# Third feed-forward layer: low-rank products per expert between the chunks, in two row groups, with the weights in four loads

## The chip, the cores and the metric

The program runs on one core of one Trainium2 chip. The metric is the device time of one execution in microseconds (us), the median of several runs. Lower is better. The core has five engines that run side by side and meet at semaphores: TensorE (PE in the profile; PEld is its weight load), VectorE (DVE), ScalarE (ACT), GpSimd (POOL) and SyncE (SP), which here issues the transfers between DRAM and the on-chip memory. TensorE writes into PSUM, eight banks of 512 float32 columns on 128 partitions; the other data are in SBUF.

## What is computed

The program is a stack of four attention layers and four feed-forward layers over 1024 tokens of width 256, each added to the residual after a layer norm. The change is in the third feed-forward layer, a mixture of eight experts of which each token takes two. Every weight of it has a low-rank part (rank 16) with factor 2:

```python
gate_delta = SCALING * (gate_lora_B @ gate_lora_A)
router_logits = xf @ gate_weight.T + xf @ gate_delta.T
probs = softmax(router_logits);  routing_weights, selected = top_k(probs, 2)
gup = einsum('th,eho->teo', xf, gate_up_proj)
gup = gup + SCALING * einsum('ter,eor->teo', einsum('th,erh->ter', xf, gup_lora_A), gup_lora_B)
gates, h = split(gup, 2);  h = silu(gates) * h
out = einsum('tei,eih->teh', h, down_proj)
out = out + SCALING * einsum('ter,ehr->teh', einsum('tei,eri->ter', h, down_lora_A), down_lora_B)
```

The kernel computes all experts for all tokens and weighs each expert's output by the token's gate, which is zero for experts not selected.

## The kernel before

One function, `ffn`, builds all four feed-forward layers; in the third one (`folded` is true) it does not multiply by the low-rank matrices per token, but folds them into the weights first: for each expert TensorE forms the product of the two low-rank factors, and VectorE adds twice that product to the weight in place.

The layer is one block: the layers before and after it end and begin at barriers. Each engine runs its own list of instructions in the order in which the code writes them; there is no scheduler, and semaphores alone hold the lists together.

The order of the layer is this.

- SP issues four loads, one after another (L889): `RW` (router weight), `GL` (the router's low-rank factors), `LO` (the low-rank factors of all experts, on 16 partitions) and `WE` (the weights of all eight experts, 3072 KB). All four add to one semaphore, `small`.
- VectorE does the layer norm, TensorE transposes the normed input (`xt_tensor`, L139, into PSUM banks 0 to 3), and ScalarE and VectorE split it into a high part `XTH` and a low part `XTL` (L147, L155).
- TensorE waits for all four loads and then forms the low-rank products of the eight experts one after another (L1087 and L1089): for expert e two products of 128x256 for the two input halves of gate-up into one bank and one of 128x256 for down into the next, alternating between banks 4, 5 and 6, 7. Each operand is float32, and the profile shows each such product as two passes. VectorE adds them to `WE` (`fold_vector`, L996, two instructions an expert). TensorE's product for the expert after next waits until VectorE has read the banks.
- TensorE forms the router's low-rank product from `GL` (L1094), VectorE adds it to `RW` and splits it, TensorE computes the logits (48 small matmuls of `RWH`, `RWL` with `XTH`, `XTL`, in bank 7), and VectorE and ScalarE do softmax, top-2 and the gates `G`.
- ScalarE rounds the first two experts' weights to `WH` and `DH` (`split_high`, L944 and L945, which wait for the folds of all eight experts), and GpSimd computes the rests `WL` and `DL` (L919, L920).
- Then come 16 chunks: expert n // 2, half n % 2 of the tokens. TensorE runs `gate_up(n + 1)` (12 matmuls of 512 columns) and then `down(n)` (12 matmuls of 256 columns, into banks 4, 5 for even n and 6, 7 for odd n). VectorE runs `product(n + 1)` (HF, L1038, and, when ScalarE has made HH, HL, L1041) and then `add(n)` (four instructions of L1054, which add the weighed output to the residual `X`). ScalarE runs the activation (SIG) and HH, and between odd chunks `split_high` of a later expert; GpSimd follows with `split_low`. The semaphores `down`, `acc`, `h` and `hl` keep the banks apart.

Of the kernel before, what the change touches and what calls it, by code (L numbers as in the profile page):

```python
# [19 lines left out]
ALU = mybir.AluOpType  # L20
AX = mybir.AxisListType

P = 128
T = 1024
NT = T // P
D = 256
# [452 lines left out]
def rot_attention(nc, c, A, name, q):  # L479
# [59 lines left out]
    with nc.Block(name) as block:  # L539
# [173 lines left out]
        def _(pe):  # L713
# [84 lines left out]
            "lg lmax lsub lexp lsum lrec lpr ltop ltops lrep lsel gsum grec gate fold foldw lora small sentinel "  # L798
            "gt half gturn gtd gb gbd")


def ffn(nc, c, A, name, f):
# [38 lines left out]
    if folded:  # L841
        WE = A.take("WE", [P, C, GU + D])
        LO = A.take("LO", [F2_R, C, 3 * D + P])
        GL = A.take("GL", [F2_R, D + E])
# [39 lines left out]
    with nc.Block(name) as block:  # L884
        @block.sync
        def _(sp):
            give_credit(sp, [s.h])
            for dst, a in small:
                sp.dma_start(dst, a).then_inc(s.small, 16)  # L889
            sp.wait_ge(s.small, 16 * n_small)  # L890
            if not folded:
# [40 lines left out]
        def _(act):  # L932
            def split_high(b, e, done):

                if folded:
                    act.wait_ge(s.foldw, 2 * C)
                elif f.quant:
                    act.wait_ge(s.deq, 2 * (e + 1))
                else:
                    act.wait_ge((s.raw0, s.raw1)[b], 32 * done[1])  # L940
                if done[0] is not None:
                    act.wait_ge(s.down, done[0])
                a, d = src(b, e)
                nc.scalar.activation(WH[b][:, :], a, ACT.Copy).then_inc(s.wh, 1)  # L944
                nc.scalar.activation(DH[b][0:I, :], d, ACT.Copy).then_inc(s.wh, 1)  # L945
# [42 lines left out]

        def fold_vector(dve):

            dve.wait_ge(s.small, 16 * n_small)
            for e in range(C):
                dve.wait_ge(s.fold, e + 1)
                b = 4 + 2 * (e % 2)
                for r, (lo, n) in enumerate(((0, GU), (GU, D))):
                    nc.vector.scalar_tensor_tensor(out=WE[:, e, lo:lo + n], in0=c.PS[:, b + r, 0:n], scalar=LORA_SCALE,  # L996
                                                   in1=WE[:, e, lo:lo + n], op0=ALU.mult, op1=ALU.add).then_inc(s.foldw, 1)

        @block.vector
        def _(dve):  # L1000
# [19 lines left out]
            if folded:  # L1020
                fold_vector(dve)
            if f.router:
# [55 lines left out]
        def _(pe):  # L1078
            xt_tensor(pe, nc, c, s)
            if folded:  # L1080
                pe.wait_ge(s.small, 16 * n_small)
                for e in range(C):
                    if e >= 2:
                        pe.wait_ge(s.foldw, 2 * (e - 1))
                    b = 4 + 2 * (e % 2)
                    for k in range(KT):
                        nc.tensor.matmul(c.PS[:, b, k * D:(k + 1) * D], LO[:, e, k * P:(k + 1) * P], LO[:, e, D:2 * D],  # L1087
                                         start=True, stop=True)
                    nc.tensor.matmul(c.PS[:, b + 1, 0:D], LO[:, e, 2 * D:2 * D + P], LO[:, e, 2 * D + P:3 * D + P],  # L1089
                                     start=True, stop=True).then_inc(s.fold, 1)  # L1090
# [44 lines left out]
            def down(n, k):  # L1135
                b, hf = (k // 2) % 2, k % 2
                if f.unrolled:
# [1504 lines left out]
def program(nc, a, out, stages=8):  # L2642
# [44 lines left out]
    if stages >= 6:  # L2687
        scalar, vector = softmax_router(True, True)
        ffn(nc, c, A, "f2", ffn_cfg(
            I=F2_I, C=F2_E, E=F2_E, K=F2_K, lora=True, router=True, router_scalar=scalar, router_vector=vector,  # L2690
            gate_incs=1, out=store(6), stored=stored,
            small=lambda b: [(b.RW[:, :, :], a["f2_r"]), (b.GL[:, :], a["f2_gl"]), (b.LO[:, :, :], a["f2_lo"]),
                             (b.WE[:, 0:F2_E, :], a["f2_w"])]))
    if stages >= 7:
# [40 lines left out]
def layout(x):  # L2735
# [22 lines left out]
    def filled(w, value):  # L2758
# [34 lines left out]
    r = lambda w: w.transpose(1, 0, 2)  # L2793
    a["f2_lo"] = np.concatenate([r(x["L2_ffn_gup_lora_A"]), t(x["L2_ffn_gup_lora_B"]),
                                 r(x["L2_ffn_down_lora_A"]), t(x["L2_ffn_down_lora_B"])], 2)
    a["f2_gl"] = np.concatenate([x["L2_ffn_gate_lora_A"], x["L2_ffn_gate_lora_B"].T], 1)
# [40 lines left out]
```

## Time and profile before

| what | value |
|---|---|
| time, median of 3 runs (lowest, highest) | 2655.2 us (2654.8, 2657.67) |
| the profiled execution, its own time | 2653.64 us |
| its span, first to last instruction | 2651.7 us |
| mean granted TensorE clock | 0.962 of full |
| busy share PE / PEld / DVE / ACT / POOL | 92% / 74% / 64% / 49% / 18% |

The profile is of one execution. Its times count from the first instruction. The third feed-forward layer lies between 2115 and 2241 us. The granted clock is the share of full speed that TensorE had: 1.00 is 2.4 GHz and 0.50 is 1.2 GHz. TensorE's busy time is of little use alone, since it is high in stages that run at half clock and in ones that run at full clock; the stages have to be read one by one, with the start times of the instructions.

### The profile page before, as it was taken

To read this page: it belongs to the slowest core of one execution; us is meant where nothing else is said; L and a number is where in the kernel's file an instruction comes from. 1 tells how busy PE (TensorE), PEld (TensorE's weight loads), DVE (VectorE), ACT (ScalarE), POOL (GpSimd) and SP (SyncE) were. 2 spreads that over 40 slices of the span, in tenths; PEclk is the share of its full clock that TensorE was granted. 3 is DMA by queue.
4 is the path that set the end of the run, shared out by engine and by line. 5 is a ranking of instruction groups with operands and counts; after the bars stand their busy time and mean duration, and the time that the engine had idled before them with its cause. 6 is when DMAs were issued, how large, how long until landed. Compare 5 with 4: busy or idle time off the path is not lost. (4 is left out here: it accounts for less than half of the span.)

```text
span 2651.7 us, 46516 instructions
## 1 busy us (share of the span) xinstructions
PE 2432.4 (92%) x16640; PEld 1965.2 (74%) x16640; DVE 1702.0 (64%) x3366; ACT 1295.3 (49%) x2660; POOL 472.7 (18%) x622
## 2 busy tenths in 40 slices
PE   6999999999999987999999999799997888899799
PEld 5978888797888876666666665688886677666587
DVE  6666665666656667666666665566765547677567
ACT  3544545445454434565555665243435223477543
POOL 2011010111101013212221210122222202321021
PEclk9999999999999988999999999799998869899899
DMA  2000000000000011110000000111101010001011
GB/s 63 17 5 16 4 20 16 4 16 4 16 4 0 1 50 43 27 27 19 19 21 23 21 17 1 31 47 47 47 30 24 10 47 14 20 21 38 21 39 44
DMA packets 37874, 61.98 MB, mean 23 GB/s; under 512 B 9280, under 2 KB 19600, under 8 KB 36560
## 3 DMA queue, kind: packets, MB, share of 16 engines
q1 hardware_dynamic: 37728, 60.03, 7.9%
q8 instruction: 92, 1.51, 0.2%
q14 instruction: 54, 0.44, 0.1%
HBM read 45.99 MB, written 1.05 MB: 18 GB/s over the span
## 5 line engine op out<-in xcount | busy, mean ns | idle before, releaser
L376 DVE TENSOR_REDUCE negmax<-PS 128x1 f32<-128x1024 f32 x128 | 156.7, 1225 | 205.8 <-PE PS L272 205.8
L163 PE MATMUL PS<-XTH,WH 128*128 128x512 f32 x624 | 253.4, 406 | 20.1 <-DVE QTL L690 11.5
L356 ACT ACTIVATE PTH<-PS 128x512 fp32r<-128x512 f32 x256 | 139.1, 596 | 248.4 <-PE PS L289 248.4
L163 PE MATMUL PS<-XTL,WH 128*128 128x512 f32 x624 | 250.4, 401 | 0.0
L163 PE MATMUL PS<-XTH,WL 128*128 128x512 f32 x624 | 250.0, 401 | 0.0
L1991 DVE COPY PT<-PS 128x512 f32<-128x512 f32 (+3 forms) x176 | 93.9, 534 | 217.6 <-PE PS L2071 216.6
L1054 DVE SCALAR_TENSOR_TENSOR X<-PS,G,X 128x256 f32<-128x256 f32 x448 | 185.2, 476 | 2.9 <-PE PS L163 2.9
L952 ACT ACTIVATE HH<-HF 128x512 fp32r<-128x512 f32 x124 | 78.4, 632 | 197.2 <-DVE HF L1038 183.2
L388 DVE TENSOR_TENSOR PTL<-PS,PTH 128x512 fp32r<-128x512 f32 x256 | 163.8, 682 | 11.9 <-ACT PTH L356 11.9
L348 ACT ACTIVATE probs<-PS,negmax 128x1024 f32<-128x1024 f32 x128 | 143.2, 1119 | 46.0 <-DVE negmax L376 46.0
L2071 PE MATMUL PS<-ident,probs 128*128 128x128 f32 x1152 | 158.7, 274 | 1.8 <-ACT PT L1883 1.7
L163 PEld LDWEIGHTS PS<-XTH,WH 128*128 128x128 f32 x624 | 120.3, 193 | 49.1 <-DVE QTL L690 15.0
L303 PE MATMUL PS<-PTH,VH 128*128 128x256 f32 x512 | 150.5, 294 | 1.9 <-DVE X L419 1.9
L471 POOL TENSOR_TENSOR R<-TA,TB 128x128 f32<-128x128 f32 (+1 forms) x128 | 65.0, 507 | 479.8 <-DVE TB L465 479.8
L2122 PE MATMUL PS<-PT,V 128*64 128x512 f32 (+3 forms) x768 | 148.1, 500 | 0.1
L163 PE MATMUL PS<-DH,HH 128*128 128x256 f32 x496 | 141.4, 285 | 3.5 <-DVE HL L1041 3.5
L303 PE MATMUL PS<-PTH,VL 128*128 128x256 f32 x512 | 144.6, 282 | 0.0
L303 PE MATMUL PS<-PTL,VH 128*128 128x256 f32 x512 | 144.5, 282 | 0.0
L1041 DVE TENSOR_TENSOR HL<-HF,HH 128x512 fp32r<-128x512 f32 x124 | 85.9, 692 | 86.5 <-ACT HH L952 86.5
L163 PEld LDWEIGHTS PS<-XTH,WL 128*128 128x128 f32 x624 | 119.8, 192 | 28.2
L1900 ACT ACTIVATE probs<-PS,negmax 128x640 f32<-128x640 f32 (+3 forms) x128 | 122.1, 954 | 37.5 <-DVE negmax L1983 37.3
L163 PE MATMUL PS<-DL,HH 128*128 128x256 f32 x496 | 140.2, 283 | 0.0
(319 smaller groups left out, 7079.6 us busy)
## 6 DMA issues: line engine op xcount, KB each, us to landing
raw<-f_wgu SPq DMA_DIRECT2D x54, 256.0 KB, 2.6
raw<-a_w SPq DMA_DIRECT2D x8, 1024.0 KB, 4.8
rawd<-f_wd SPq DMA_DIRECT2D x54, 128.0 KB, 2.5
rawo<-a_wo SPq DMA_DIRECT2D x16, 256.0 KB, 2.6
CH<-QH SPq DMA_DIRECT2D x32, 128.0 KB, 2.3
CL<-QL SPq DMA_DIRECT2D x32, 128.0 KB, 2.3
raw<-a_w SPq DMA_DIRECT2D x8, 384.0 KB, 3.0
WE<-f_w SPq DMA_DIRECT2D x1, 3072.0 KB, 13.0
```

The lines of the kernel that those rows point to most:

```text
L163: mm = nc.tensor.matmul(out, a[la], b[rb], start=start and n == 0, stop=stop and n == len(parts) - 1)
L303: mm = nc.tensor.matmul(a, b, d, start=start, stop=stop)
L348: nc.scalar.activation(c.probs[:, n % RING, 0:p.keys[n]], unit_scores(c, p, n), ACT.Exp, bias=c.negmax[:, n % RING:n % RING + 1], accum_ou ...
L356: nc.scalar.activation(p.pt(p.units[n], j, nb), c.PS[:, T_BANK + m % 2, 0:nb * P] .rearrange("p (b q) -> p b q", q=P), ACT.Copy).then_inc( ...
L376: nc.vector.tensor_reduce(c.negmax[:, n % RING:n % RING + 1], unit_scores(c, p, n), AX.X, ALU.max, negate=True).then_inc(s.max, 1)
L388: nc.vector.tensor_tensor(p.ptl(p.units[n], j, nb), c.PS[:, T_BANK + m % 2, 0:nb * P] .rearrange("p (b q) -> p b q", q=P), p.pt(p.units[n] ...
L1041: nc.vector.tensor_tensor(HL[0:I, k % 2, :], HF[0:I, k % 2, :], HH[0:I, k % 2, :].bitcast(F32), ALU.subtract).then_inc(s.hl, 1)
L1054: nc.vector.scalar_tensor_tensor(out=c.X[:, t + j, :], in0=ps[:, j, :], scalar=g, in1=c.X[:, t + j, :], op0=ALU.mult, op1=ALU.add).then_in ...
L1900: nc.scalar.activation(probs_view(u), score_view(u), ACT.Exp, bias=negmax[:, u % 2, 0:1], accum_out=rsum[:, g % 4, p.head[u], tq:tq + 1]). ...
L1991: nc.vector.tensor_copy(PT[p.quad[u] % 2][:, h0:h1, k0:k1, (p.tile[u] % 4) * P:(p.tile[u] % 4 + 1) * P], c.PS[:, T_BANK_ + m % 2, 0:(h1 - ...
L2071: mm = nc.tensor.transpose(c.PS[:, T_BANK_ + m % 2, b * P:(b + 1) * P], probs_block(u, h, k), c.ident[:, :])
L2122: mm = nc.tensor.matmul(c.PS[64 * h:64 * h + 64, O_BANK_, cols], V[:, i % 3, k, :], PT[half_][:, h, k, cols], start=(k == 0), stop=(k == n ...
```

## The change

The change touches `ffn` for the folded layer, and the layout of its inputs.

- The weights come in four loads with a semaphore each (`we0` to `we3`): expert 0, expert 1, experts 2 to 4, experts 5 to 7. They are no longer part of `small`, and SP issues them after the small loads. The low-rank factors come in two loads: on partitions 0 to 15 the first input half of gate-up and down, on partitions 32 to 47 the second input half, with a second copy of the factor that both halves share. Together the two hold 576 KB, where the one load before held 448 KB.
- Fold of one expert: the products for the two input halves are read from different partitions (rows 0 to 15 and 32 to 47 of TensorE's array) and go to two different banks. VectorE's add for gate-up reads both banks with one instruction, and down takes one more, as before.
- Only experts 0 and 1 are folded ahead of the router. The fold of expert e, from 2 to 7, goes into chunk n = 2(e - 2): on TensorE between `gate_up(n + 1)` and `down(n)`, with a wait until `add(n - 1)` is done, since it uses banks 6 and 7; on VectorE after `add(n)`. On TensorE `down(n + 1)`, which writes banks 6 and 7, waits until VectorE has added the fold.
- ScalarE's `split_high` of expert e waits for the folds up to e, no longer for all.

```diff
@@ SP
+            if folded:
+                for sem, e, n in ((s.we0, 0, 1), (s.we1, 1, 1), (s.we2, 2, 3), (s.we3, 5, 3)):
+                    sp.dma_start(WE[:, e:e + n, :], f.wgu[:, e:e + n, :]).then_inc(sem, 16)
...
@@ ACT, split_high
-                    act.wait_ge(s.foldw, 2 * C)
+                    act.wait_ge(s.foldw, 2 * (e + 1))
@@ DVE
+        def fold_vector(dve, e):
+            dve.wait_ge((s.we0, s.we1, s.we2, s.we2, s.we2, s.we3, s.we3, s.we3)[e], 16)
+            dve.wait_ge(s.fold, e + 1)
+            b = 4 if e == 0 else 6
+            nc.vector.scalar_tensor_tensor(out=WE[:, e, 0:GU].rearrange("p (k n) -> p k n", k=KT), in0=c.PS[:, b:b + 2, 0:D],
+                                           scalar=LORA_SCALE, in1=WE[:, e, 0:GU].rearrange("p (k n) -> p k n", k=KT),
+                                           op0=ALU.mult, op1=ALU.add).then_inc(s.foldw, 1)
+            nc.vector.scalar_tensor_tensor(out=WE[:, e, GU:GU + D], in0=c.PS[:, b, D:2 * D], scalar=LORA_SCALE,
+                                           in1=WE[:, e, GU:GU + D], op0=ALU.mult, op1=ALU.add).then_inc(s.foldw, 1)
...
-                fold_vector(dve)
+                for e in range(2):
+                    fold_vector(dve, e)
...
                     add(4 * i + k, k, 2 * i + k // 2)
+                    if folded and k % 2 == 0 and more:
+                        fold_vector(dve, 2 * i + k // 2 + 2)
@@ PE
+            def fold(e):
+                b = 4 if e == 0 else 6
+                for k in range(KT):
+                    rows = slice(k * PAD, k * PAD + F2_R)
+                    nc.tensor.matmul(c.PS[:, b + k, 0:D], LO[rows, e, 0:P], LO[rows, e, P:P + D], start=True, stop=True)
+                nc.tensor.matmul(c.PS[:, b, D:2 * D], LO[0:F2_R, e, P + D:2 * P + D], LO[0:F2_R, e, 2 * P + D:3 * D],
+                                 start=True, stop=True).then_inc(s.fold, 1)
...
-                for e in range(C):
-                    if e >= 2:
-                        pe.wait_ge(s.foldw, 2 * (e - 1))
...
-                pe.wait_ge(s.foldw, 2 * (C - 1))
+                for e in range(2):
+                    fold(e)
+                pe.wait_ge(s.foldw, 2)
@@ PE, down(n)
+                    if folded and n % 2 == 0 and n // 2 + 2 < C:
+                        pe.wait_ge(s.gate, f.gate_incs)
+                        pe.wait_ge(s.acc, CREDIT + per_unit * (n + 1))
+                        fold(n // 2 + 2)
+                    if folded and n % 2 == 1 and n // 2 + 2 < C:
+                        pe.wait_ge(s.foldw, 2 * (n // 2 + 3))
                 pe.wait_ge(s.hl, n + 1)
```

On TensorE, ahead of the router, before the change (`LO` are the low-rank factors, `GL` those of the router; the rows that follow are the logits). The pairs of rows on `LO` are one expert each; there are eight:

```order
4404 L139 MATMUL PS<-ident_53,XN_50 128x128 x16
4405 L1087 MATMUL PS<-LO_16597 128x256 x2
4406 L1089 MATMUL PS<-LO_16597 128x256
4407 L1087 MATMUL PS<-LO_16597 128x256 x2
4408 L1089 MATMUL PS<-LO_16597 128x256
4409 L1087 MATMUL PS<-LO_16597 128x256 x2
...
4420 L1089 MATMUL PS<-LO_16597 128x256
4421 L1094 MATMUL PS<-GL_16598 128x8 x2
4422 L163 MATMUL PS<-RWH_16583,XTH_51 128x8
```

The same place after the change:

```order
4404 L139 MATMUL PS<-ident_53,XN_50 128x128 x16
4405 L1095 MATMUL PS<-LO_16597 128x256 x2
4406 L1096 MATMUL PS<-LO_16597 128x256
4407 L1095 MATMUL PS<-LO_16597 128x256 x2
4408 L1096 MATMUL PS<-LO_16597 128x256
4409 L1105 MATMUL PS<-GL_16598 128x8 x2
4410 L163 MATMUL PS<-RWH_16583,XTH_51 128x8
```

Two of the eight pairs are left ahead of the logits. On TensorE after the change, at the first chunk: the end of `gate_up(1)`, the fold of expert 2, the start of `down(0)`; the same stands at chunks 2, 4, 6, 8 and 10:

```order
4480 L163 MATMUL PS<-XTL_52,WH_160_16569 128x512
4481 L163 MATMUL PS<-XTH_51,WL_162_16571 128x512
4482 L1095 MATMUL PS<-LO_16597 128x256 x2
4483 L1096 MATMUL PS<-LO_16597 128x256
4484 L163 MATMUL PS<-DH_164_16573,HH_16579 128x256
4485 L163 MATMUL PS<-DL_166_16575,HH_16579 128x256
```

Before, `down` followed `gate_up` there directly. On VectorE after the change, the same chunk: `product(1)`, `add(0)`, the fold of expert 2, `product(2)`:

```order
1384 L1046 TENSOR_TENSOR HF_16578<-PS,SIG_16577 128x512 [waits f0_sig,f0_gu]
1385 L1049 TENSOR_TENSOR HL_16580<-HF_16578,HH_16579 128x512 [waits f0_hh]
1386 L1062 SCALAR_TENSOR_TENSOR X_49<-PS,G_16594,X_49 128x256 [waits f0_acc,f0_down]
1387 L1062 SCALAR_TENSOR_TENSOR X_49<-PS,G_16594,X_49 128x256 x3
1388 L1000 SCALAR_TENSOR_TENSOR WE_16596<-PS,WE_16596 128x512 [waits f0_fold,f0_we2]
1389 L1003 SCALAR_TENSOR_TENSOR WE_16596<-PS,WE_16596 128x256
1390 L1046 TENSOR_TENSOR HF_16578<-PS,SIG_16577 128x512 [waits f0_sig,f0_gu]
```

The two instructions of the fold stand between `add` and the next `product`, and they wait for TensorE's fold and for the load of their expert.

## Rows read from the trace of the kernel before

**Rows 1.** Windows of the layer: stretch, us, busy per engine (instructions), granted clock, DMA.
```profile
2125.30:2128.60 3.30, 0.05 (x1) 0.00 (x0) 1.24 (x2) 1.88 (x2) 0.00 (x0) 1.00 1.02 439
...
2130.60:2153.20 22.60, 21.50 (x52) 16.86 (x53) 8.63 (x20) 0.00 (x0) 0.00 (x0) 0.50 0.00 0
2153.20:2163.60 10.40, 10.38 (x48) 10.31 (x48) 0.00 (x0) 0.00 (x0) 0.00 (x0) 0.50 0.01 2
...
2167.30:2173.00 5.70, 5.69 (x13) 4.51 (x14) 2.06 (x5) 0.66 (x2) 1.88 (x2) 0.50 0.00 0
2173.00:2236.30 63.30, 63.30 (x360) 55.36 (x358) 43.33 (x87) 24.53 (x43) 11.96 (x12) 1.00 0.00 1
```

**Rows 2.** Timeline ahead of the chunks: start, us, engine, line, operation [idle before].
```profile
2117.12 0.42 SPq L889 DMA_DIRECT2D LO<-f_lo  x1
...
2121.67 3.67 PE L139 MATMUL PS<-ident,XN 128*128 128x128 f32 x16 [6.64 <-DVE XN L124]
...
2126.01 0.69 DVE L155 TENSOR_TENSOR XTL<-PS,XTH 128x512 fp32r<-128x512 f32 x1 [0.16 <-ACT XTH L147]
...
2130.66 2.07 PE L1087 MATMUL PS<-LO 16*128 16x256 f32 x4 [5.31 <-DMA WE<-f_w]
...
2133.38 1.91 PE L1087 MATMUL PS<-LO 16*128 16x256 f32 x4
...
2135.94 1.91 PE L1087 MATMUL PS<-LO 16*128 16x256 f32 x4
...
2151.54 1.02 DVE L996 SCALAR_TENSOR_TENSOR WE<-PS,WE 128x512 f32<-128x512 f32 x2 [1.54 <-PE PS L1089]
...
2153.22 0.35 PE L163 MATMUL PS<-RWH,XTH 128*128 128x8 f32 x1 [1.07 <-DVE RWL L1182]
```

**Rows 3.** Transfers: the two loads, KB and us from issue to landing.
```profile
WE<-f_w SPq DMA_DIRECT2D x1, 3072.0 KB, 13.0
...
LO<-f_lo SPq DMA_DIRECT2D x1, 448.0 KB, 6.5
```

**Rows 4.** Timeline of TensorE and VectorE in one chunk, and of the last `down`.
```profile
2226.44 0.28 PE L163 MATMUL PS<-DH,HH 128*128 128x256 f32 x1
2226.57 0.28 PE L163 MATMUL PS<-DL,HH 128*128 128x256 f32 x1
...
2227.88 0.40 PE L163 MATMUL PS<-XTH,WH 128*128 128x512 f32 x1
...
2228.64 1.65 DVE L1054 SCALAR_TENSOR_TENSOR X<-PS,G,X 128x256 f32<-128x256 f32 x4
...
2230.68 0.28 PE L163 MATMUL PS<-DH,HH 128*128 128x256 f32 x1
...
2237.26 0.39 PE L163 MATMUL PS<-DH,HH 128*128 128x256 f32 x1 [0.74 <-DVE HL L1041]
2237.49 0.28 PE L163 MATMUL PS<-DL,HH 128*128 128x256 f32 x1
```

**Rows 5.** Timeline of TensorE in the fourth feed-forward layer, around small float32 products.
```profile
2536.71 0.39 PE L163 MATMUL PS<-XTH,WL 128*128 128x512 f32 x1
2537.03 1.13 PE L1132 MATMUL PS<-GT,SEL 32*128 32x512 f32 x4
2538.09 0.39 PE L163 MATMUL PS<-DH,HH 128*128 128x256 f32 x1
2538.31 0.28 PE L163 MATMUL PS<-DL,HH 128*128 128x256 f32 x1
```

**Rows 6.** Windows of that layer: its router, the start of its chunks, such products.
```profile
2510.00:2511.00 1.00, 0.79 (x7) 0.82 (x8) 0.06 (x1) 0.00 (x0) 0.00 (x0) 0.98 0.67 238
2511.00:2512.00 1.00, 1.00 (x7) 1.00 (x6) 0.00 (x0) 0.00 (x0) 0.00 (x0) 0.50 0.00 0
2520.00:2524.00 4.00, 4.00 (x10) 3.13 (x11) 3.48 (x31) 2.87 (x5) 1.96 (x2) 0.50 0.00 0
...
2536.00:2538.00 2.00, 2.00 (x9) 0.87 (x7) 1.25 (x3) 0.48 (x2) 1.41 (x2) 1.00 0.00 0
```

More of the change, by code:

```diff
@@ L798 @@
             "lg lmax lsub lexp lsum lrec lpr ltop ltops lrep lsel gsum grec gate fold foldw lora small sentinel "
-            "gt half gturn gtd gb gbd")
+            "gt half gturn gtd gb gbd we0 we1 we2 we3")
 def ffn(nc, c, A, name, f):
@@ L842, in ffn @@
         WE = A.take("WE", [P, C, GU + D])
-        LO = A.take("LO", [F2_R, C, 3 * D + P])
+        LO = A.take("LO", [PAD + F2_R, C, 3 * D])
         GL = A.take("GL", [F2_R, D + E])
@@ L889, in _ @@
                 sp.dma_start(dst, a).then_inc(s.small, 16)
+            if folded:
+                for sem, e, n in ((s.we0, 0, 1), (s.we1, 1, 1), (s.we2, 2, 3), (s.we3, 5, 3)):
+                    sp.dma_start(WE[:, e:e + n, :], f.wgu[:, e:e + n, :]).then_inc(sem, 16)
+                for sem in (s.we0, s.we1, s.we2, s.we3):
+                    sp.wait_ge(sem, 16)
             sp.wait_ge(s.small, 16 * n_small)
@@ L987, in _ @@
             step(C // 2 - 1, False)
-        def fold_vector(dve):
-            dve.wait_ge(s.small, 16 * n_small)
-            for e in range(C):
[L993 to L997, printed above, removed]
+        def fold_vector(dve, e):
[7 more added lines that the diff above has]
+                                           in1=WE[:, e, GU:GU + D], op0=ALU.mult, op1=ALU.add).then_inc(s.foldw, 1)
         @block.vector
@@ L1079, in _ @@
             xt_tensor(pe, nc, c, s)
+            def fold(e):
[5 more added lines that the diff above has]
+                                 start=True, stop=True).then_inc(s.fold, 1)
             if folded:
                 pe.wait_ge(s.small, 16 * n_small)
-                for e in range(C):
-                    if e >= 2:
-                        pe.wait_ge(s.foldw, 2 * (e - 1))
[L1085 to L1090, printed above, removed]
-                pe.wait_ge(s.foldw, 2 * (C - 1))
+                for e in range(2):
+                    fold(e)
+                pe.wait_ge(s.foldw, 2)
                 for k in range(KT):
@@ L2690, in program @@
             I=F2_I, C=F2_E, E=F2_E, K=F2_K, lora=True, router=True, router_scalar=scalar, router_vector=vector,
-            gate_incs=1, out=store(6), stored=stored,
-            small=lambda b: [(b.RW[:, :, :], a["f2_r"]), (b.GL[:, :], a["f2_gl"]), (b.LO[:, :, :], a["f2_lo"]),
-                             (b.WE[:, 0:F2_E, :], a["f2_w"])]))
+            gate_incs=1, out=store(6), stored=stored, wgu=a["f2_w"],
+            small=lambda b: [(b.RW[:, :, :], a["f2_r"]), (b.GL[:, :], a["f2_gl"]), (b.LO[0:F2_R, :, :], a["f2_lo"][:, :, 0:3 * D]),
+                             (b.LO[PAD:PAD + F2_R, :, 0:D + P], a["f2_lo"][:, :, 3 * D:])]))
     if stages >= 7:
@@ L2793, in layout @@
     r = lambda w: w.transpose(1, 0, 2)
-    a["f2_lo"] = np.concatenate([r(x["L2_ffn_gup_lora_A"]), t(x["L2_ffn_gup_lora_B"]),
-                                 r(x["L2_ffn_down_lora_A"]), t(x["L2_ffn_down_lora_B"])], 2)
+    lora_a = r(x["L2_ffn_gup_lora_A"])
+    lora_b = t(x["L2_ffn_gup_lora_B"])
+    a["f2_lo"] = np.concatenate([lora_a[:, :, 0:P], lora_b, r(x["L2_ffn_down_lora_A"]), t(x["L2_ffn_down_lora_B"]),
+                                 lora_a[:, :, P:], lora_b], 2)
     a["f2_gl"] = np.concatenate([x["L2_ffn_gate_lora_A"], x["L2_ffn_gate_lora_B"].T], 1)
```

## The prediction

> **What bounds the kernel now.** I read the windows of the layer first, then its timeline, the table of transfers, one chunk, and last the fourth feed-forward layer, because it already does something like the new step. The windows split the layer in two [rows 1]. From 2173.0 to 2236.3 us TensorE works without a gap at clock 1.00: the chunks are bound by TensorE. Ahead of them it also looks busy (21.5 of 22.6 us, then 10.38 of 10.40), but at clock 0.50, with products of 16 rows and then with the logits; nothing else of weight runs there. So this layer has some 36 us from the end of the transposes (2121.67 + 3.67 = 2125.34) to the logits' end in which TensorE does little. The timeline says why [rows 2]: TensorE stands 5.31 us until the load of all weights has landed, at 2130.66, then folds eight experts at 2.56 us each (2133.38 to 2135.94), VectorE ends the last fold at 2151.54 + 1.02 = 2152.56, and the logits start at 2153.22. The chain is load, TensorE, VectorE, TensorE, and it is all on the path.
>
> **What goes ahead of the router.** The sum is made between the end of the transposes and the start of the logits, since from there to the first chunk nothing changes.
>
> *Start of the first fold.* It waits for the low-rank factors alone. They were issued at 2117.12 and landed 6.5 us later, at 2123.6 [rows 2, 3]. The two new loads hold 576 KB instead of 448 KB, the second is issued 0.46 us later (one issue is 0.42 us long). If the time grows with the size, 6.5 x 576 / 448 = 8.4 us, they land by 2125.5; if it doesn't, at 2124. TensorE is at its transposes until 2125.34, so the fold starts at about 2125.5.
>
> *The weights.* The one load needed 7.0 us from the factors' landing to its own, at 2130.6 [rows 3], or 0.9 us for each 384 KB. The loads of experts 0 and 1 stand first, so they land at about 2126.4 and 2127.3. VectorE is not free before 2126.01 + 0.69 = 2126.70 [rows 2]. The third and fourth load land by about 2131.5, long before chunk 0 asks for them. SP's later waits hold nothing back, as it issues nothing more in this layer.
>
> *Two folds.* A fold is six passes of 0.43 us at half clock now. With the two input halves side by side it is four: 1.7 us at half clock, 0.85 us at full. The clock was 1.00 from 2125.3 to 2128.6 before [rows 1], though TensorE stood still then, so either may hold. VectorE then needs 1.02 us for each expert, the first starting between 2126.75 and 2127.6, the second ending between 2128.8 and 2130.0. From the last fold's end to the logits' start it took 2153.22 - 2152.56 = 0.66 us, and the router's low-rank product, which now waits only for expert 0, fits beside expert 1. The logits thus start between 2129.5 and 2130.7, and I take 2130.5, close to the late end, since a load or a wait in between can only delay. **Gain: 2153.2 - 2130.5 = 22.7 us** (22.5 to 23.7 by this working; 17.5 if the loads spoil it, below).
>
> **What comes back in the chunks.** Six folds now stand between `gate_up(n + 1)` and `down(n)` on TensorE, which has no gap there: `down` starts at 2226.44 and 2230.68, a period of 4.24 us, of which `gate_up` takes 2.80 [rows 4]. Each fold costs its full length. The trace of before shows no fold at full clock among full matmuls; the nearest rows are in the fourth layer [rows 5]. There, two float32 products of 32 rows and 512 columns, on two row groups and into two banks, stand in the same place. A 512-column matmul of `gate_up` is followed by the next after 2.80 / 12 = 0.23 us, so `down` was due at 2536.94; it starts at 2538.09, and its second matmul comes 0.22 us later instead of 0.13 [rows 4, 5]. That insertion cost 1.15 + 0.09 = 1.24 us. Its four passes have twice the columns of a fold's, so one takes 0.43 us at full clock: 1.71 us one after the other, 0.85 us in two pairs. They ran in pairs, and 0.39 us went to entering and leaving. A fold is 0.21 us a pass, in four steps if the halves pair up: 0.85 us again, plus 0.39. I take 1.24 us; the bounds are 0.85 (nothing for the switch) and 1.67 (six steps and the switch).
>
> The rule behind the 0.39 us stands in the Trainium skill, "TensorEngine Tiling", Key Properties: changing the tiling mode, not just the tile, drains TensorE. It speaks against this change, which adds twelve such switches, and by that rule the trace agrees, at about 0.2 us a switch. Without the drain the sum below would come out 2.3 us lower.
>
> *The wait for VectorE.* `down(n + 1)` now waits until VectorE has added the fold, and `down(n + 1)`, `gate_up(n + 3)` and all behind them are queued there. Let T be the end of `gate_up(n + 1)` on TensorE. `down(n)` is issued by T + 1.24 + 1.44, and its last result is there 0.2 us later; `add(n)` takes 1.65 us [rows 4] and the fold 1.02 [rows 2], so VectorE is done at T + 5.55. TensorE, through `gate_up(n + 2)`, comes to the wait at T + 1.24 + 1.44 + 2.80 = T + 5.48. So it stalls for about 0.1 us, and a start after a wait costs another 0.1 us (0.23 instead of 0.13 to the next matmul, at 2237.26) [rows 4]. I take 0.25 us for each fold; below, nothing. The other new wait, the fold's for `add(n - 1)`, is nearly free: that add ends at 2228.64 + 1.65 = 2230.29, TensorE comes at 2230.68 [rows 4]. The slack is 0.4 us; VectorE was busy for 43.3 of the chunks' 63.3 us [rows 1]; six folds of 1.02 us make it 49.5 of 72, so it catches up. ScalarE's `split_high` stands behind VectorE's next `product`, which stands behind the fold, so its new condition is always met.
>
> **Cost: 6 x (1.24 + 0.25) = 9.0 us** (5.1 to 11.5).
>
> *The clock.* The chunks start cold and the clock rises 5.7 us later [rows 1]; in the fourth layer it was still at half 4.0 us after 2520.0 [rows 6]. How this falls after the change depends on when the stage starts; a microsecond more or less at half clock costs or gives 0.5 us. I put it at zero, with 1.5 us each way in the range. The rest of the program begins at a barrier and moves along.
>
> **Sum.** -22.7 + 9.0 = -13.7 us. The profiled execution took 2653.64 us itself (span 2651.7), 1.6 us less than the median of 2655.2; it would become 2639.9 us, and the median 2641.5. I forecast 2641 us.
>
> **The rivals.**
>
> *A. The folds pull the clock down among the chunks (slower).* For it speaks that 22.6 us of nothing but such products never raised the clock from 0.50 [rows 1]; against it that in the fourth layer the clock stayed at 1.00 with an insertion of the same length [rows 6], and that full matmuls fill the rest of each period, some 8.5 us of 10. Price: work that takes x us at full clock takes 2x, so the gain of 13.7 us is gone when 13.7 us of the chunks' 63.3 us of work [rows 1] fall to half. That is the point from which it decides. If about 55 us of it ran so, from the first folds on, the time would be 2641 + 55 = 2696 us. Chance 4%.
>
> *B. The halves do not pair up.* Six passes and the switch are 1.67 us, or 1.92 with the stall: 6 x 1.92 = 11.5 us come back, and two folds ahead of the router cost 0.9 to 1.7 us more. 2655.2 - 22.7 + 11.5 + 1.2 = 2645 us. For it: the second product on rows 0 to 15 stands behind the others. Against: rows 5. Chance 12%.
>
> *C. The loads eat the front.* More and shorter pieces, on two sets of 16 partitions, may land as late as the single load did; then the first fold starts at 2130.7 and the logits 5.2 us later than forecast: 2655.2 - 17.5 + 9.0 = 2647 us. For it: 448 KB took 6.5 us while 3072 KB needed only 7.0 us more [rows 3], so a transfer to 16 partitions is slow. Against: the same numbers leave the factors 2 us of slack behind the transposes. The Trainium skill, "DMA: Bandwidth & Descriptors", Rules for kernel authors, advises to coalesce small transfers into one; no run here shows what splitting this load costs. Chance 10%.
>
> *D. The logits run at full clock.* If the clock, 1.00 at 2125 to 2128 [rows 1], holds through the two folds, the 10.4 us of logits halve: 2636 us. Against it: in the fourth layer they began at 0.98 and fell to 0.50 at once [rows 6]. Chance 7%.
>
> *E. The change is used up by several of these*, a time between 2650 and 2660. Losses of 8.5 us and more need B and C together and a new stall. Chance 5%.
>
> **How the numbers follow.** The forecast has 62%, A 4%, B 12%, C 10%, D 7%, E 5%. A measurement of this kernel can tell about 0.2% (5.3 us) from no change. Faster by more: the forecast, B, C and D, 91%. Within: E, 5%. Slower: A, 4%. The range takes the bounds of the two terms (folds at 5.1 us and an early clock: 2636; B and C: up to 2648) and D: 2635 to 2648.
>
> **What would show it.** In the profile after: the first product of `LO` at about 2125.5, the logits at 2130 to 2131, the first `gate_up` at about 2144.6; in the chunks, 1.25 us between the end of `gate_up` and `down`, with pairs of passes starting together; waits of TensorE for the fold of about 0.1 us; clock 1.00 throughout. The prediction is wrong if the clock in the chunks shows 0.50, if TensorE waits for a load at 2125 to 2131, or if the waits for VectorE grow past half a microsecond each.

## The result and the profile after

| what | before | after |
|---|---|---|
| time, median of 4 runs each (lowest to highest) | 2655.0 us (2652.38 to 2657.67) | 2635.64 us (2633.37 to 2637.39) |
| the profiled execution, its span | 2651.7 us | 2633.2 us |

After / before is 0.9927, 95% interval 0.9909 to 0.9944: faster by 19.4 us. The prediction was 2641 us, faster by 13.7. The kernel after, without any edit, was compared with the kernel before twice more, and there it gained less: 0.9945 (0.9931 to 0.9958) and 0.9946 (0.9933 to 0.9960), 13.3 and 14.8 us. So two comparisons show 13 to 15 us for the change, and the first shows some 5 us more. To see what the change does, the layer is measured by itself, from its first layer-norm instruction to that of the next layer. In the kernel before, the timeline has these two and TensorE's first `gate_up` matmul so:

```profile
2116.26 2.71 DVE L114 BATCH_NORM_STATS2 stats<-X 128x6 f32<-128x256 f32 x8 [0.32 <-PEq L1322]
...
2167.31 0.80 PE L163 MATMUL PS<-XTH,WH 128*128 128x512 f32 x1 [3.71 <-POOL DL L920]
...
2240.98 2.71 DVE L114 BATCH_NORM_STATS2 stats<-X 128x6 f32<-128x256 f32 x8 [0.32 <-PEq L884]
```

In the kernel after:

```profile
2114.76 2.71 DVE L114 BATCH_NORM_STATS2 stats<-X 128x6 f32<-128x256 f32 x8 [0.32 <-PEq L1339]
...
2141.97 0.79 PE L163 MATMUL PS<-XTH,WH 128*128 128x512 f32 x1 [3.71 <-POOL DL L926]
...
2222.59 2.71 DVE L114 BATCH_NORM_STATS2 stats<-X 128x6 f32<-128x256 f32 x8 [0.32 <-PEq L885]
```

The layer went from 124.72 to 107.83 us, 16.9 us less. Of the 18.5 us between the two spans, 1.5 lie ahead of the layer, where the change does nothing. Below, "into the layer" counts from this first instruction.

The windows of the layer after answer to [rows 1]:

```profile
2123.80:2127.70 3.90, 2.82 (x17) 2.14 (x16) 3.61 (x10) 1.88 (x2) 0.00 (x0) 0.93 1.04 434
2127.90:2138.30 10.40, 10.36 (x48) 10.27 (x48) 0.01 (x1) 0.00 (x0) 0.00 (x0) 0.50 0.20 86
...
2141.90:2144.80 2.90, 2.83 (x7) 2.25 (x8) 1.99 (x5) 0.12 (x1) 1.94 (x3) 0.50 0.00 0
2144.80:2218.10 73.30, 73.30 (x403) 59.65 (x401) 49.56 (x99) 25.27 (x44) 11.86 (x12) 1.00 0.00 1
```

The 22.6 us of products at half clock have become 3.9 us, at a clock of 0.93. The logits still take 10.4 us at 0.50. The chunks at clock 1.00 are longer (73.3 us for 63.3), and only 2.9 us of them run at 0.50 instead of 5.7.

The timeline ahead of the chunks, which answers to [rows 2], tells how the 22.6 us went:

```profile
2115.63 1.52 SPq L890 DMA_DIRECT2D LO<-f_lo  x2
2117.19 2.01 SPq L893 DMA_DIRECT2D WE<-f_w  x4
...
2120.18 3.67 PE L139 MATMUL PS<-ident,XN 128*128 128x128 f32 x16 [6.64 <-DVE XN L124]
2123.78 0.94 PE L1095 MATMUL PS<-LO 16*128 16x256 f32 x4
...
2126.81 0.42 DVE L1003 SCALAR_TENSOR_TENSOR WE<-PS,WE 128x256 f32<-128x256 f32 x1
...
2127.88 0.35 PE L163 MATMUL PS<-RWH,XTH 128*128 128x8 f32 x1 [0.92 <-DVE RWL L1199]
```

The first fold follows the transposes with no wait to speak of (TensorE waited 0.3 us in all for `LO`). VectorE starts to add the two folds at 2125.27, 0.07 us after the end of its last `XTL`, ends at 2127.23, and the logits start 0.65 us later, 13.12 us into the layer; before it was 36.96. The loads, which answer to [rows 3]:

```profile
WE<-f_w SPq DMA_DIRECT2D x2, 1152.0 KB, 10.8
WE<-f_w SPq DMA_DIRECT2D x2, 384.0 KB, 7.3
LO<-f_lo SPq DMA_DIRECT2D x1, 384.0 KB, 6.6
LO<-f_lo SPq DMA_DIRECT2D x1, 192.0 KB, 7.3
```

One chunk with a fold on TensorE and the start of the next `down`, which answers to [rows 4, 5]:

```profile
2158.52 0.39 PE L163 MATMUL PS<-XTH,WL 128*128 128x512 f32 x1
2158.84 0.70 PE L1095 MATMUL PS<-LO 16*128 16x256 f32 x4
2159.38 0.59 PE L1096 MATMUL PS<-LO 16*128 16x256 f32 x2
2159.90 0.39 PE L163 MATMUL PS<-DH,HH 128*128 128x256 f32 x1
2160.12 0.28 PE L163 MATMUL PS<-DL,HH 128*128 128x256 f32 x1
...
2164.01 0.39 PE L163 MATMUL PS<-XTH,WL 128*128 128x512 f32 x1
2164.29 0.39 PE L163 MATMUL PS<-DH,HH 128*128 128x256 f32 x1
2164.51 0.28 PE L163 MATMUL PS<-DL,HH 128*128 128x256 f32 x1
```

The last matmul of `gate_up` starts at 2158.52, so `down` was due at 2158.75. It starts at 2159.90, and its second matmul is 0.09 us later than usual: 1.15 + 0.09 = 1.24 us, as the insertion in the fourth layer cost. The starts of successive `down` are 5.48 and 4.385 us apart in turn (2164.29 - 2159.90 is the second), instead of 4.24 and 4.24. A fold therefore costs 5.48 + 4.385 - 8.48 = 1.385 us in all: 1.24 for the insertion, and 0.145 at the next `down`, which waits for VectorE: it starts 0.05 us late (0.28 after the last `gate_up` matmul instead of 0.23), and its second matmul 0.09 us later than usual (0.22 instead of 0.13). In the view of waits, over the chunks, it is a line of six (us in all, times, longest):

```profile
PEld PS L163 <- DVE WE L1003: 1.9, 6, 0.4
```

These 0.3 us each are waits of the weight load, which overlaps the matmuls; the matmuls lose 0.145 us of them.

The layer's 16.9 us add up: the first `gate_up` starts 27.21 us into the layer instead of 51.05 (-23.84), six folds cost 6 x 1.385 (+8.3), and the clock rises 2.82 us after that start instead of 5.73, worth half of the difference (-1.45): -17.0 us.

### The profile page after: what moved, and what is told of

The parts are those of the page before. It is cut to its first block and busy times, and to the rows that moved or that the text cites. A ratio compares the mean times of both kernels' runs of the same rounds, so it can differ in the third digit from the quotient of the medians.

```text
span 2633.2 us, 46538 instructions
## 1 busy us (share of the span) xinstructions
PE 2420.6 (92%) x16640; PEld 1951.9 (74%) x16640; DVE 1703.5 (65%) x3366; ACT 1295.4 (49%) x2660; POOL 471.5 (18%) x622
## 3 DMA queue, kind: packets, MB, share of 16 engines
HBM read 46.12 MB, written 1.05 MB: 18 GB/s over the span
## 5 line engine op out<-in xcount | busy, mean ns | idle before, releaser
L471 POOL TENSOR_TENSOR R<-TA,TB 128x128 f32<-128x128 f32 (+1 forms) x128 | 63.3, 494 | 480.8 <-DVE TB L465 480.8
```

## The experiments

Each median is of five executions, of four for the first line and of eleven for e1_one_load, and the ratio is to the kernel before. Since medians of the same kernel in different comparisons lie up to 4 us apart, most verdicts rest on the layer's rows of one profiled execution each, and the medians stand beside them; "rise" is the time from the first `gate_up` to the clock's rise.

| run | median us | ratio (95%) | layer us | logits into layer | `gate_up` into layer | rise us |
|---|---|---|---|---|---|---|
| after | 2635.64 | 0.9927 (0.9909 to 0.9944) | 107.83 | 13.12 | 27.21 | 2.82 |
| e0_again | 2639.87 | 0.9945 (0.9931 to 0.9958) | 108.86 | 12.84 | 26.92 | 5.68 |
| e0_third | 2638.74 | 0.9946 (0.9933 to 0.9960) | 109.19 | 12.97 | 27.05 | 6.08 |
| e1_one_load | 2647.98 | 0.9980 (0.9971 to 0.9989) | 116.79 | 21.58 | 35.67 | 3.81 |
| e2_one_row_group | 2639.80 | 0.9948 (0.9934 to 0.9961) | 112.11 | 13.71 | 27.79 | 5.25 |
| e3_all_in_front | 2637.79 | 0.9939 (0.9925 to 0.9953) | 111.36 | 23.43 | 37.52 | 6.14 |
| e4_fold_before_add | 2639.21 | 0.9941 (0.9928 to 0.9955) | 108.51 | 13.10 | 27.18 | 6.21 |
| e5_split_early | 2636.92 | 0.9936 (0.9923 to 0.9950) | 106.76 | 14.80 | 25.04 | 5.19 |
| e6_both | 2632.45 | 0.9923 (0.9909 to 0.9936) | 105.84 | 14.72 | 24.95 | 5.11 |
| e7_full_rows | 2643.99 | 0.9961 (0.9948 to 0.9975) | 113.73 | 18.74 | 32.37 | 3.93 |
| e8_split_after_lsub | 2633.37 | 0.9930 (0.9916 to 0.9943) | 103.57 | 13.31 | 23.51 | 3.48 |

**The kernel once more.** No edit: is the rise of the clock part of the change or chance? Runs e0_again and e0_third are the same kernel in two other comparisons.

> The changed kernel unaltered, beside the experiments on the same chip. Measured before: the layer (its first layer-norm instruction to that of the next layer) is 107.82 us long, 124.72 before the change: 16.9 us less. Of these 23.8 us came ahead of the logits, 8.3 us were given back by six folds of 1.39 us, and 1.45 us came from the clock, which rose 2.8 us after the first gate_up and not 5.7. Theory 1 (the clock's rise is luck of the start time): the layer differs by up to 1.5 us between executions while the front and the folds repeat within 0.2 us. Rival: it repeats at 107.8 us within 0.2 us, and then the rise belongs to the change.

> The changed kernel unaltered once more, for its layer and its clock. Theory 1 (the clock's rise is luck): first gate_up 26.9 to 27.2 us into the layer, folds of 1.385 us, and a layer between 107.8 and 108.9 us that goes with half the time from the first gate_up to the clock's rise (2.8 us: 107.8; 5.7 us: 108.9). Rival: a layer outside of that.

The window of e0_again at the first chunks:

```profile
2142.60:2148.30 5.70, 5.65 (x13) 4.46 (x14) 2.05 (x6) 0.70 (x2) 1.92 (x2) 0.50 0.00 0
```

The first chunks ran 5.7 us at 0.50, as before the change, not 2.9. The layer lasted 108.86 us and, in e0_third, 109.19 us (0.3 above the expected range): 15.9 and 15.5 us less than before. So 1.0 to 1.4 us of the first profile's 16.9 came with the moment at which the clock rose; that moment differs from run to run of one kernel. The rest of the 18.5 us between the spans lies in layers that the change doesn't touch, and no run here says why they were shorter in that comparison.

**One load for the weights.** The four loads become one, and TensorE waits for it ahead of the first fold; pairing and folds in the chunks stay.

```diff
-                for sem, e, n in ((s.we0, 0, 1), (s.we1, 1, 1), (s.we2, 2, 3), (s.we3, 5, 3)):
-                    sp.dma_start(WE[:, e:e + n, :], f.wgu[:, e:e + n, :]).then_inc(sem, 16)
+                sp.dma_start(WE[:, :, :], f.wgu[:, 0:C, :]).then_inc(s.we0, 16)
...
+                pe.wait_ge(s.we0, 16)
                 for e in range(2):
                     fold(e)
```

> The change with the weights in one load again, for which TensorE waits ahead of the first fold, as before the change. Theory 1 (the prediction's step: the load was worth the wait of 5.3 us): the first fold starts 14.4 us into the layer instead of 9.0, the layer is 5.4 us longer; since the clock is then down again, two folds and the router's low-rank product run at half clock, another 2 us: 115 us. Rival 1 (the weights were not what was waited for, since VectorE's adds would wait for little else): under 2 us longer. Rival 2 (split loads land later than one): no change or a gain.

Timeline and transfer of this run:

```profile
2133.05 1.22 PE L1093 MATMUL PS<-LO 16*128 16x256 f32 x4 [7.06 <-DMA WE<-f_w]
...
2138.59 0.34 PE L163 MATMUL PS<-RWH,XTH 128*128 128x8 f32 x1 [1.13 <-DVE RWL L1198]
```

```profile
WE<-f_w SPq DMA_DIRECT2D x1, 3072.0 KB, 13.5
```

TensorE stands 7.06 us for the load, and the folds behind that pause run at clock 0.50, so the logits start 8.7 us later than in e0_again. The median is 8.1 us above e0_again's, and the intervals lie apart. Splitting the load, with the wait that it lets TensorE drop, is worth about half of the whole gain. The edit joins two things, one load and TensorE's wait for it, and no run has the one load with VectorE alone waiting. An estimate from these rows: the load landed at 2119.42 + 13.5 = 2132.9, VectorE's two adds take 2.0 us, and the logits follow 0.65 us later, so they would start 18.5 us into the layer, 5.7 us later than in e0_again; the rest of the 8.7 us would be TensorE's wait. The load was issued at 2119.42, behind two factor loads, and landed 13.5 us later: the first fold started 1.6 us later into the layer than before the change, and that is why the cost is larger than expected.

**One row group.** All factors on partitions 0 to 15 in one load, as before; the halves' products still go to two banks.

```diff
...
-                    rows = slice(k * PAD, k * PAD + F2_R)
-                    nc.tensor.matmul(c.PS[:, b + k, 0:D], LO[rows, e, 0:P], LO[rows, e, P:P + D], start=True, stop=True)
+                    nc.tensor.matmul(c.PS[:, b + k, 0:D], LO[:, e, k * P:(k + 1) * P], LO[:, e, D:2 * D], start=True, stop=True)
...
```

> The change with both input halves on rows 0 to 15, as before the change, in the same banks and places. Theory 1 (the halves pair up, and entering and leaving cost 0.39 us whatever the rows): six passes in line, a fold among the chunks costs 1.68 us instead of 1.25, with the wait for VectorE 1.8 instead of 1.39, the layer is 6 x 0.43 + 0.9 = 3.5 us longer: 111.3 us. Rival 1 (the pairing is worth nothing as the third product stands behind the first in the same rows): no change. Rival 2 (the switch is paid for two row groups only): 1.28 us a fold, about as now, 108 us.

The same place in a chunk, on TensorE:

```profile
2162.47 0.39 PE L163 MATMUL PS<-XTH,WL 128*128 128x512 f32 x1
2162.79 1.13 PE L1094 MATMUL PS<-LO 16*128 16x256 f32 x4
2163.76 0.59 PE L1095 MATMUL PS<-LO 16*128 16x256 f32 x2
2164.28 0.38 PE L163 MATMUL PS<-DH,HH 128*128 128x256 f32 x1
2164.50 0.28 PE L163 MATMUL PS<-DL,HH 128*128 128x256 f32 x1
```

The four passes of the halves take 1.13 us instead of 0.70, and `down` starts 1.81 us after the last `gate_up` matmul instead of 1.38: two steps of 0.21 us more. The halves do run side by side in the kernel after. The period of two chunks gives 1.80 us a fold, so pairing saves 0.41 us in each, 2.5 us in six, and 0.6 to 0.9 us ahead of the chunks (logits at 13.71, against 12.84 to 13.12 in the three profiles of the kernel after). The layer is 3.25 us longer than in e0_again; the medians (2639.80 and 2639.87) don't show it. Entering and leaving cost the same with one row group: 1.58 + 0.10 - 6 x 0.215 = 0.39 us.

**Full rows.** Is that 0.39 us the price of using few rows? The same kernel with the factors on all 128 partitions, rows 16 to 127 zero, so that the products use the whole array; what is computed stays the same.

```diff
-        LO = A.take("LO", [PAD + F2_R, C, 3 * D])
+        LO = A.take("LO", [P, C, 3 * D + P])
...
+    a["f2_lo"] = np.concatenate([a["f2_lo"], np.zeros((P - F2_R,) + a["f2_lo"].shape[1:], a["f2_lo"].dtype)], 0)
```

> The change with the low-rank factors on all 128 partitions, rows 16 to 127 filled with zeros by the host, one load of 3584 KB: the folds' six passes use the whole array like the matmuls around them. The longer load makes the front some 7 to 8 us longer; what counts is the step from down to down. Theory 1 (entering and leaving cost 0.39 us because the folds use a part of the rows, and the page on tiling of the Trainium skill gives the reason): six passes of 0.214 us and no more, 4.24 + 1.29 = 5.53 us from down to down. Rival (the 0.39 us come from float32 passes beside rounded ones, or from the semaphore ahead of the fold): 4.24 + 1.29 + 0.39 = 5.92 us, as with 16 rows in one row group (5.90).

The same place on TensorE:

```profile
2176.23 0.39 PE L163 MATMUL PS<-XTH,WL 128*128 128x512 f32 x1
2176.46 1.02 PE L1094 MATMUL PS<-LO 128*128 128x256 f32 x4
2177.32 0.59 PE L1095 MATMUL PS<-LO 128*128 128x256 f32 x2
2177.57 0.47 PE L163 MATMUL PS<-DH,HH 128*128 128x256 f32 x1
2177.87 0.28 PE L163 MATMUL PS<-DL,HH 128*128 128x256 f32 x1
```

The first pass starts 0.23 us after the last `gate_up` matmul, at once, where it took 0.32 us with 16 rows. The insertion costs 1.34 - 0.23 + 0.18 = 1.29 us (0.18, since the second matmul of `down` comes after 0.30 us instead of 0.12): six passes of 0.215 us and nothing else. The step from `down` to `down` says the same: 5.44 us with the fold and 4.46 for the next, 1.42 us a fold in all, where e2 has 1.80. So the 0.39 us hang on the change of shape between 128 and 16 rows, and six passes without it cost about what four steps with it do. The clock differed too: it rose during these folds ahead of the router (0.50 until 2132.5 us, 0.92 from 2132.5 to 2133.7, then 1.00), where under the folds of 16 rows in e3, below, it fell to 0.50; no run separates the rows from the pauses around them. As a kernel it is worse: 3584 KB of factors landed 11.5 us after their issue, and the first fold started 12.43 us into the layer instead of 9.02.

**All folds in front.** Loads and pairing stay, but all eight folds run ahead of the router, and none in the chunks.

```diff
-                    if folded and n % 2 == 0 and n // 2 + 2 < C:
-                        pe.wait_ge(s.gate, f.gate_incs)
-                        pe.wait_ge(s.acc, CREDIT + per_unit * (n + 1))
-                        fold(n // 2 + 2)
...
-                for e in range(2):
+                for e in range(C):
+                    if e >= 2:
+                        pe.wait_ge(s.foldw, 2 * (e - 1))
                     fold(e)
```

> The change with all eight folds ahead of the router again (four loads and two row groups stay; folds alternate between banks 4, 5 and 6, 7). Theory 1 (each fold costs 1.39 us among the chunks, and 1.71 us in front, since products of 16 rows do not hold the clock): six more folds in front cost 6 x 1.71 = 10.3 us, the chunks get 8.3 us back, the layer is 2 us longer: 109.8 us. Rival 1 (the clock holds in front): folds of about 1.1 us bound by VectorE's adds of 1.02, 6.5 us, the layer is 1.8 us shorter: 106.0 us. Rival 2 (the place between the chunks is what the change gains from, as its name says): 8 us longer or more.

Windows of its folds, and one of the last folds on TensorE:

```profile
2126.60:2130.60 4.00, 3.67 (x23) 2.76 (x23) 3.25 (x6) 1.88 (x2) 0.00 (x0) 0.93 1.05 441
2130.60:2139.10 8.50, 8.25 (x31) 5.96 (x28) 5.03 (x10) 0.00 (x0) 0.00 (x0) 0.50 0.28 119
```

```profile
2135.32 1.37 PE L1093 MATMUL PS<-LO 16*128 16x256 f32 x4
...
2137.03 1.37 PE L1093 MATMUL PS<-LO 16*128 16x256 f32 x4
```

The clock falls to 0.50 after the first folds, and a fold then takes 1.71 us (2135.32 to 2137.03). `gate_up` starts 10.6 us later than in e0_again, and the chunks, at 4.24 us each, give 8.3 us back. The layer is 2.5 us longer, 0.2 of it by a later rise of the clock. The medians do not separate the two (2637.79 and 2639.87). The placement between the chunks, which stands first in the change's name, is thus the small part: e3, which leaves it out, keeps 13.4 of e0_again's 15.9 us in the layer.

**Fold before add.** VectorE adds the fold ahead of `add(n)` instead of behind it, to take away the wait.

```diff
+                    if folded and k % 2 == 0 and more:
+                        fold_vector(dve, 2 * i + k // 2 + 2)
                     add(4 * i + k, k, 2 * i + k // 2)
-                    if folded and k % 2 == 0 and more:
-                        fold_vector(dve, 2 * i + k // 2 + 2)
```

> The change with VectorE's two instructions of a fold ahead of add(n) and not behind it. In the two profiles of the change the next down starts 4.385 us after the one with the fold, where 4.24 is the undisturbed period: 0.145 us of wait a fold. Theory 1 (that wait is for VectorE's chain of down(n), add(n), fold): VectorE does the fold while down(n) runs, 4.24 us again, the layer is 6 x 0.145 = 0.9 us shorter, 106.9 to 108.0 us after the clock's luck. Rival (the 0.145 us are the semaphore itself, at the start of any down behind a wait): still 4.38 us, no change. A second rival: add(n) is now late and the fold of the next pair waits for it, 5.5 us and more instead of 5.48.

Three rows of VectorE, in one chunk:

```profile
2157.48 0.68 DVE L1000 SCALAR_TENSOR_TENSOR WE<-PS,WE 128x512 f32<-128x512 f32 x1
2158.08 0.42 DVE L1003 SCALAR_TENSOR_TENSOR WE<-PS,WE 128x256 f32<-128x256 f32 x1
2158.41 1.65 DVE L1062 SCALAR_TENSOR_TENSOR X<-PS,G,X 128x256 f32<-128x256 f32 x4
```

VectorE starts to add the fold 1.05 us after `down` starts (2156.43) instead of 3.32, the wait of TensorE for `WE` is gone, and two chunks take 5.38 + 4.34 us instead of 5.48 + 4.385: a fold now costs 1.24 us. The sum of the two steps confirms the 0.145 us and its cause. The single step did not come as expected: the next `down` comes after 4.34 us and not 4.24, since the 0.09 us that the second matmul behind a fold comes late fall into that step, and the step with the fold became shorter instead. It is 0.9 us a layer, below what the medians can show.

**The first split earlier.** Expert 0 and 1 are ready long before the logits end, but ScalarE rounds them behind the softmax. Here it does so ahead of it.

```diff
...
+            if folded:
+                for b in range(2):
+                    split_high(b, b, (None, 1))
             if f.router:
                 f.router_scalar(act, nc, c, s, RW=RW, RWH=RWH, EX=EX, SC=SC, PR=PR, E=E, n_small=n_small)
-            for b in range(0 if folded else 1, 2):
-                split_high(b, b, (None, 1))
...
```

> The change with ScalarE rounding the weights of experts 0 and 1 ahead of the router's exponential, right after their folds, so that GpSimd has the rests ready when the logits are done. In the profiles of the change TensorE stood 3.7 us between the logits and the first gate_up, waiting for GpSimd's second instruction. Theory 1 (the stand is that order on ScalarE and nothing else): the first gate_up starts 23.3 us into the layer and not 27.1, and the layer is 3.7 us shorter, 104.1 to 105.2 us. Rival 1 (the gates are needed soon after, so VectorE's router work holds down(0) or the fold of expert 2): the first gate_up comes early, but the layer is under 2 us shorter. Rival 2 (the clock): TensorE starts the chunks at once after the logits and the clock's rise is later against the first gate_up, which takes back up to 1.5 us.

The stand of TensorE between the logits and the first `gate_up` is gone, but `gate_up` started only 1.9 us earlier than in e0_again, at 25.04 and not at 23.3, since the logits started 2.0 us later; the layer of 106.76 us is longer than Theory 1 had it. VectorE and then GpSimd there:

```profile
2129.79 1.29 DVE L1200 CAST RWH<-RW 128x16 fp32r<-128x16 f32 x1
2131.11 0.65 DVE L1202 TENSOR_TENSOR RWL<-RW,RWH 128x16 fp32r<-128x16 f32 x1
```

```profile
2129.78 1.27 POOL L925 TENSOR_TENSOR WL<-WE,WH 128x512 fp32r<-128x512 f32 x1 [24.71 <-ACT DH L951]
2131.00 0.73 POOL L926 TENSOR_TENSOR DL<-WE,DH 128x256 fp32r<-128x256 f32 x1
```

The copy of 128x16 to `RWH` takes 1.29 us, as long as GpSimd's operation that began 0.01 us ahead of it, and `RWL` ends when `DL` does; the logits start 0.15 us later, at 2131.91. So the earlier split put GpSimd's work in the way of two tiny instructions on the path. Moving it was right, and its place was wrong.

**Both edits.** e4 and e5 together.

> The two edits together. Theory 1 (they are independent): the layer is 4.6 us shorter than that of the change, 103.2 to 104.3 us after the clock's luck, and the time about 2635 us where the change took 2639.9 in the last comparison. Rival: the fold ahead of add(0) waits longer in the first chunk since the gates come late, and the two give less than their sum, under 3.5 us.

2632.45 us, and a layer of 105.84, 3.0 us shorter than in e0_again and not 4.6: the two gains add up as e4 and e5 measured them (1.24 us a fold, `gate_up` at 24.95), but e5 had brought less than expected.

**The split behind the router's copies.** e6, with one wait in ScalarE's list, so that the split starts only when VectorE has finished `RWL`.

```diff
             if folded:
+                act.wait_ge(s.lsub, 1)
                 for b in range(2):
                     split_high(b, b, (None, 1))
```

> The two edits of the run before last (early rounding, VectorE's fold ahead of add), and ScalarE waits until VectorE has split the router's weight before it rounds the first experts' weights. In both runs with early rounding the logits started 14.7 to 14.8 us into the layer, where the change has them at 12.8 to 13.1: VectorE's copy of 128x16 took 1.29 us instead of 0.18 and the subtraction after it 0.65 instead of 0.18, and both ended as an instruction of GpSimd ended. Theory 1 (VectorE's copy and its subtraction with two SBUF inputs stand while GpSimd's subtraction holds what they share): with GpSimd's work moved behind them they take 0.18 us again, the logits start at 13.1, the first gate_up at 23.3, the layer is 1.6 us shorter than in the run with both edits, 104.2 us, or 105.3 if the clock rises late. Rival (the copy is slow because ScalarE reads the same weights or loads a table): still 1.3 us, no change, 105.8 us.

VectorE at the same place:

```profile
2126.87 0.17 DVE L1201 CAST RWH<-RW 128x16 fp32r<-128x16 f32 x1
2127.08 0.18 DVE L1203 TENSOR_TENSOR RWL<-RW,RWH 128x16 fp32r<-128x16 f32 x1
```

The copies take 0.17 and 0.18 us again. This wait moves ScalarE's rounding as well as GpSimd's work, so by itself it does not tell which of the two had held VectorE; the ends do, since in e5 both VectorE instructions ended within 0.03 us of GpSimd's, and nothing of ScalarE's ended there (its roundings end at 2130.33 and 2130.64). The logits start at 13.31 and `gate_up` at 23.51. The layer takes 103.57 us, the shortest of all. In the same comparison e8 has 2633.37 us and the kernel after 2638.74, 5.4 us more; one of e8's five, at 2638.88, lies among those of the kernel after, but the layer, 5.6 us shorter than in e0_third, says the same. So e8 beats both kernels; against e6 (2632.45, another comparison) the medians say nothing, while the layer is 2.3 us shorter, 0.8 of it by the earlier rise of the clock.

## Why the prediction came out as it did

The mechanism held, place by place, and three terms of the sum were mis-sized.

- **What bounds the layer: right.** The wait for the weights and the folds behind it went off the path. From the logits' start to the first `gate_up` it took 14.09 us, before and after. One reading was off without consequence: from the end of the transposes (2125.34) to the logits' end (2163.6) it is 38 us, not 36; no term is made from it.
- **The front, forecast -22.7, measured -23.84 (-24.13 in e0_again).** The start of the first fold (forecast 9.24 us into the layer, measured 9.02) and the 0.65 us from the last add to the logits came as written; the first two weight loads landed some half a microsecond sooner than written (issued at 2117.19 and 2117.83, 7.3 us each). The step that missed is the choice within "the logits thus start between 2129.5 and 2130.7": the late end was taken, since "a load or a wait in between can only delay". Nothing delayed: the folds ran at a clock of 0.93, and VectorE added them without a gap behind its last `XTL`, so that the early end came true and 0.1 us more.
- **The folds, forecast +9.0, measured +8.3.** The 1.24 us from the fourth layer was exact. The 0.25 us for the wait was too much: it measured 0.145 (e4 takes it away). The start after a wait cost the 0.1 us that [rows 4] gave; the wait itself was 0.05 us and not 0.1, and the rounding up to 0.25 had no row.
- **The clock, forecast 0 with 1.5 each way.** It gave 1.45 us in the first profile and nothing to speak of in e0_again and e0_third. As a chance it was rightly left in the range, and it is no part of the change.
- The three errors point the same way, 1.2 + 0.7 + 1.45 us; with the 1.5 us that the layers ahead were shorter they make up the distance between -13.7 and the spans' -18.5. Against the medians of the two later comparisons (-13.3 and -14.8) the forecast is off by 0.4 and 1.1 us. That is in part luck: the layer itself gained 15.9 and 15.5 us there, about 2 us more than the sum, and the medians show less of it.
- **Rival A: no.** The clock was 1.00 from 2144.80 to the end of the chunks, through all six folds.
- **Rival B: no.** e2 shows what it would have cost: 0.41 us a fold.
- **Rival C: no in the kernel after.** TensorE waited 0.3 us for the factors. e1 shows that a late landing of the weights, with TensorE waiting for it, is the dearest thing here, 8 us; but that comes from one load, not from splitting. The Trainium skill, "DMA: Bandwidth & Descriptors", Rules for kernel authors, advises to coalesce many small transfers into one large one. Whoever counted these four loads, of 384 to 1152 KB, as small and joined them would lose that: the four move the same bytes, and what counts is that the first 384 KB land 7.3 us after their issue, not 13.5.
- **Rival D: no.** The logits ran at 0.50, from 2127.90 on.
- **Rival E: no.** None of the losses came; the time was 2635.64 us.
- **The drain.** What the switch costs is shown: 0.39 us a fold with 16 rows, on one row group (e2) or on two, and none with 128 rows (e7). By the Trainium skill, "TensorEngine Tiling (Array Packing)", Key Properties, changing the tiling mode drains TensorE. The trace agrees with that in the cost; a drain as such is not to be seen in the rows.

## What to carry to other kernels

A load that only some later step needs in full should be split by consumer before anything else is moved: here that, with the wait it made needless, was about half of the gain, and the placement of the folds between full-clock matmuls, which is the eye-catching part, gave 2.5 us of 16. Before small products are put among large ones, price the switch from a row at the same place in the same program; here one row gave 1.24 us, and it was exact. When work is moved ahead to fill an idle engine, look at which tiny instructions of another engine it will run beside.

## What was not expected of the hardware

A VectorE instruction of 0.17 us took 1.29 us when GpSimd's elementwise operation (1.27 us) had begun 0.01 us ahead of it (e5 against e8), and a like stall stands in the kernel after. VectorE and GpSimd there:

```profile
2141.97 1.26 DVE L1245 TENSOR_TENSOR EX<-PR,RP 128x64 f32<-128x64 f32 x1
```

```profile
2141.87 1.28 POOL L925 TENSOR_TENSOR WL<-WE,WH 128x512 fp32r<-128x512 f32 x1
```

In e8, where GpSimd is idle by then, the same instruction takes 0.23 us:

```profile
2141.46 0.23 DVE L1249 TENSOR_TENSOR EX<-PR,RP 128x64 f32<-128x64 f32 x1
```

ScalarE stood idle during that stall but for its first 0.04 us, so it is no rival there. This stall cost nothing: it starts when the first `gate_up` does (2141.97), and VectorE, having made the gates, stands another 2.35 us until TensorE's results for `product(0)` are there; before the change the same stall began with the first `gate_up` too (2167.32 and 2167.31). The stalls of e5 and e6, ahead of the logits, were on the path. The Trainium skill, "SBUF — State Buffer", Who interferes with whom, states it: VectorE and GpSimd share one pair of ports, and where both need it, whoever starts first holds it for the whole instruction. The trace agrees, to 0.1 us: the delayed copy in e5 ended at 2131.08, and GpSimd's operation at 2131.05; in the kernel after it is 2143.23 and 2143.15. The second surprise is that products of 16 rows, filled up with zeros to 128, cost nothing at the switch where the 16 rows alone cost 0.39 us (e7).
